# Depthwise-convolution taps spread over four engines, narrower attention products, weight pieces spread over the turns, and a q product issued one step earlier

**Trace summary.** How to read it: one execution, slowest core, us unless ns; L and a number is a source line. 1 busy time by engine, 2 the same in 40 slices (tenths; PEclk the granted TensorE clock), 3 DMA queues, 4 the chain that set the end, 5 groups by cost and what they waited for, 6 DMA issues and landing times.

```text
span 537.0 us, 10118 instructions; the slowest of 8 cores (529.8 to 537.0 us)
## 1 busy us (share of the span) xinstructions
PE 482.9 (90%) x3324; PEld 463.1 (86%) x3324; DVE 338.1 (63%) x921; ACT 313.5 (58%) x693; POOL 305.9 (57%) x408
## 2 busy tenths in 40 slices
PE   5479888888878889999999999999999999999991
PEld 3368777787778879999999999999999999999991
DVE  7588999999889783154464464455673755734333
ACT  3378889899779765543544543554545545455540
POOL 4986888887544413554654654654646546455541
PEclk9579999999899998999999999999999999999996
DMA  8452444443322413000020020020020200000000
GB/s 210 119 164 67 117 124 121 119 130 97 82 69 70 135 27 102 1 31 2 1 87 1 0 87 1 1 87 1 12 76 1 78 2 1 26 2 27 1 26 22
DMA packets 21204, 31.24 MB, mean 58 GB/s; under 512 B 2622, under 2 KB 11966, under 8 KB 21152
## 3 DMA queue, kind: packets, MB, share of 16 engines
q1 hardware_dynamic: 21152, 30.60, 20.2%
HBM read 16.48 MB, written 6.89 MB: 44 GB/s over the span
## 4 chain that ended last, share of the span: by engine, by line
PE 66%; DVE 18%; DMA 4%; issue 4%; ACT 3%; POOL 3%; SPq 1%; DVEq 0%; POOLq 0%; ACTq 0%
PE bank L597 27%; PE bank L610 26%; DVE conv L824 5%; DVE nscore L866 4%; PE bank L548 3%; PE bank L447 2%; PE bank L574 2%; DMA q_stack<-q_lo 2%; DVE x_in L890 1%; PE bank L485 1%; PE bank L577 1%; ACT prob L712 1%; DVE k_all L851 1%; DVE attended L880 1%; DMA wq<-in_wqkv 1%
## 5 line engine op out<-in xcount | busy, mean ns | idle before, releaser
L1095 POOL TENSOR_TENSOR k_room<-x_in,h_hi 128x392 fp32r<-128x392 f32 (+2 forms) x144 | 148.2, 1029 | 147.3 <-ACT x_in L753 143.6
L750 ACT ACTIVATE h_hi<-bank,vecs 128x392 fp32r<-128x392 f32 (+2 forms) x144 | 80.6, 560 | 161.4 <-PE bank L597 161.2
L597 PE MATMUL bank<-z_hi,w1h 128*128 128x392 f32 (+2 forms) x288 | 95.8, 333 | 1.2 <-DVE z_lo L972 1.1
L597 PE MATMUL bank<-z_lo,w1h 128*128 128x392 f32 (+2 forms) x288 | 94.0, 326 | 0.0
L597 PE MATMUL bank<-z_hi,w1l 128*128 128x392 f32 (+2 forms) x288 | 93.9, 326 | 0.0
L610 PE MATMUL bank<-h_hi,w2h 128*128 128x392 f32 (+2 forms) x288 | 93.6, 325 | 0.0
L610 PE MATMUL bank<-k_room,w2h 128*128 128x392 f32 (+2 forms) x288 | 93.5, 325 | 0.0
L610 PE MATMUL bank<-h_hi,w2l 128*128 128x392 f32 (+2 forms) x288 | 93.4, 324 | 0.0
L753 ACT ACTIVATE x_in<-bank,vecs 128x392 f32<-128x392 f32 (+2 forms) x144 | 79.6, 552 | 0.0
L515 PE MATMUL bank<-vt,probt 98*98 98x98 f32 x576 | 63.0, 253 | 0.0
L712 ACT ACTIVATE prob<-nscore,nmax 98x196 f32<-98x196 f32 x144 | 58.2, 455 | 3.8 <-DVE nmax L866 2.8
(11 more groups left out here) (109 smaller groups left out, 879.8 us busy)
## 6 DMA issues: line engine op xcount, KB each, us to landing
x_in<-in_xa SPq DMA_DIRECT2D x12, 294.0 KB, 4.6
k_room<-k_all SPq DMA_DIRECT2D x24, 147.0 KB, 2.5
proj_in<-relu_d SPq DMA_DIRECT2D x9, 392.0 KB, 3.6
relu_d<-relu SPq DMA_DIRECT2D x18, 147.0 KB, 2.9
q_stack<-q_hi SPq DMA_DIRECT2D x24, 98.0 KB, 2.0
y<-in_xr SPq DMA_DIRECT2D x4, 392.0 KB, 5.9
out<-r SPq DMA_DIRECT2D x4, 392.0 KB, 2.7
y<-in_xr SPq DMA_DIRECT2D x4, 336.0 KB, 3.4
```

What stands on the lines that cost most here:

```text
L597: mm = pe.matmul(hid[f % 2][:, 0:T], w[:, k, f * P:(f + 1) * P], x[:, k, :], start=n == 0, stop=n == 3 * KT - 1)
L750: act.activation(h_hi[:, b % HRING, 0:T], hid[f % 2][:, 0:T], ACT.Gelu, bias=col("b1", f)).then_inc(a_g, 1)
L1095: pool.tensor_tensor(h_lo[:, b % HRING, 0:T], h_f[b % 3][:, 0:T], h_hi[:, b % HRING, 0:T].bitcast(F32), ALU.subtract).then_inc(g_hl, 1)
```

**Old kernel.**

- median of 3 runs: 536.57 us
- the profiled execution's own time: 538.83 us
- span of its slowest core (core 3): 537.0 us
- spans of all cores: 529.8 to 537.0 us
- busy share of the span: TensorE, VectorE, ScalarE, GpSimd: 90%, 63%, 58%, 57%
- the last 336 us (MLP and norms): TensorE busy: 323.1 us

**Task.**

```python
def cascaded_attn(xw, Wqkv, bqkv, Wdw, bdw, Wproj, bproj, attn_bias):   # xw: windows of 14x14 pixels, 256 channels
    bias = attn_bias[:, BIAS_IDXS]
    chunks = jnp.split(xw, NH, axis=1)            # NH = 4 heads of 64 channels
    feats, feat = [], chunks[0]
    for i in range(NH):
        if i > 0:
            feat = feat + chunks[i]               # head i needs the result of head i - 1
        q, k, v = jnp.split(conv1x1(feat, Wqkv[i], bqkv[i]), [16, 32], axis=1)
        q = depthwise_conv_5x5(q, Wdw[i]) + bdw[i]     # 25 taps, padding 2
        attn = softmax(einsum('bcn,bcm->bnm', q, k) * SCALE + bias[i])      # 196 x 196
        feat = einsum('bdm,bnm->bdn', v, attn)
        feats.append(feat)
    return conv1x1(relu(concatenate(feats)), Wproj, bproj)

x = layernorm(src + windows_back(cascaded_attn(windows(src), ...)), norm1_w, norm1_b)
h = conv1x1(gelu(conv1x1(x, Wfc1, bfc1)), Wfc2, bfc2)                       # 256 -> 2048 -> 256
return layernorm(x + h, norm2_w, norm2_b)
```

**Change tried.** The taps are divided anew: VectorE 13 (6, 3 and 4 at k = -1, 0 and 1), GpSimd 6, ScalarE 3 products (one at each of k = -1, 0, 1), and the last three taps become TensorE products with diagonal matrices (`conv_sum`). ScalarE makes those matrices from an identity, anew for each head; it copies the summed products out of the bank with the convolution's bias (`copy_sum`), and GpSimd adds the copy between its fifth and sixth tap. The product of q is issued at the end of the step before, after that step's other TensorE work; `conv_sum` stands at the end of step k = -2, and the v product waits for `copy_sum`, as they share a bank. The attention products move 66 columns in place of 98, except in the last turn. GpSimd's weight pieces are 3 in the first turn, 1 in each of the next ten and 4 in the last, and their staging tiles and the load of the second residual are moved to suit. The identity is loaded earlier, into a zeroed 128x128 tile.

```diff
--- before.py
+++ after.py
@@ -89,16 +89,17 @@
-DVE_TAPS, POOL_TAPS = 15, 5
-TAPS_BY = {-1: 7, 0: 11, 1: DVE_TAPS}
-ACT_TAPS_AT = (-2, -1, -1, 0, 1)
+DVE_TAPS, POOL_TAPS, ACT_TAPS, PE_TAPS = 13, 6, 3, 3
+TAPS_BY = {-1: 6, 0: 9, 1: DVE_TAPS}
+ACT_TAPS_AT = (-1, 0, 1)
+SUM_AT = -1
+DIAG_AT = {0: (0,), 1: (1,), 2: (2,)}
 Q_SPLIT_AT = 3
-ACT_TAPS = len(ACT_TAPS_AT)
-POOL_ORDER = [("own", 0), ("own", 1)]
-for tap_number in range(max(POOL_TAPS - 2, ACT_TAPS)):
-    POOL_ORDER += [("act", tap_number)] if tap_number < ACT_TAPS else []
-    POOL_ORDER += [("own", tap_number + 2)] if tap_number + 2 < POOL_TAPS else []
-CONV_STEPS, POOL_STEPS = DVE_TAPS + 2, 2 * POOL_TAPS - 1 + ACT_TAPS
+PIECES_AT = [3] + [1] * (TURNS - 2) + [4]
+POOL_ORDER = [("own", 0), ("own", 1), ("act", 0), ("own", 2), ("act", 1), ("own", 3), ("act", 2), ("own", 4), ("sum", 0), ("own", 5)]
+CONV_STEPS, POOL_STEPS = DVE_TAPS + 2, 2 * POOL_TAPS + ACT_TAPS
 LN0 = UNITS - 8
@@ -126,10 +127,14 @@
+DIAGS = [1 + sum(a.head != b.head for a, b in zip(ALL_TURNS[:t], ALL_TURNS[1:t + 1])) for t in range(TURNS)]
...
     before = POOL_ORDER[:POOL_ORDER.index((kind, n)) + 1]
-    return sum(1 if k == "act" or m == 0 else 2 for k, m in before)
+    return sum(2 if k == "own" and m else 1 for k, m in before)
 def front_of(step):
@@ -180,7 +185,8 @@
         vecs = sb("vecs", [P, NVEC])
-        ident = sb("ident", [HALF, HALF])
+        eye = sb("eye", [P, P])
+        ident = eye[0:HALF, 0:HALF]
         small = sb("small", [P, 12])
...
         scrap = sb("scrap", [P, 1])
@@ -192,7 +198,10 @@
         conv_pool, tap = sb("conv_pool", [P, N]), sb("tap", [P, N])
-        tap_act = [sb(f"tap_act{b}", [P, N]) for b in range(2)]
+        tap_room = sb("tap_room", [P, 2 * N])
+        tap_act = [tap_room[:, 0:N], tap_room[:, N:2 * N]]
+        diag, conv_pe = sb("diag", [P, PE_TAPS, P]), sb("conv_pe", [P, N])
         q_hi, q_lo = (sb(n, [P, N], F32R) for n in ("q_hi", "q_lo"))
@@ -230,7 +239,9 @@
         both = lambda name, shape, dt=F32: [sb(f"{name}{w}", shape, dt) for w in (1, 2)]
-        tsum, tsum_hi, tsum_lo = both("tsum", [P, TM]), both("tsum_hi", [P, TM], F32R), both("tsum_lo", [P, TM], F32R)
+        tsum = sb("tsum1", [P, TM]), tap_room
+        tsum_hi, tsum_lo = both("tsum_hi", [P, TM], F32R), both("tsum_lo", [P, TM], F32R)
         vcol, rcol = both("vcol", [HALF, 4]), both("rcol", [HALF, 4])
...
         rdiag = [[sb(f"rdiag_{n}{w}", [HALF, TM], F32R) for n in ("hi", "lo")] for w in (1, 2)]
@@ -252,7 +263,7 @@
         s_wq, s_vec, s_wk, s_wv = sem("wq_loaded"), sem("vecs_loaded"), sem("wk_loaded"), sem("wv_loaded")
-        s_tab = sem("bias_ident_loaded")
+        s_tab = sem("bias_loaded")
         s_gate, v_gate = sem("sync_waited"), sem("vector_waited")
...
         g_split_hi, g_split = sem("weights_hi_done"), sem("weights_split")
@@ -269,6 +280,8 @@
         a_tap = sem("tap_product")
+        p_tap, a_dg, a_ps = sem("tap_sum"), sem("diag_made"), sem("tap_sum_copied")
+        s_eye0, s_eye = sem("eye_zeroed"), sem("ident_loaded")
         a_e, a_pt, a_r = sem("exp_done"), sem("probt_copied"), sem("relu_done")
...
         v_s, v_rs, v_n, v_f = sem("scores_read"), sem("sums_inverted"), sem("attended_scaled"), sem("feat_ready")
@@ -308,13 +321,13 @@
         PIECE = 512
-        stage = [t[:, 0:PIECE] for t in (*z, r, sq)]
+        stage = [t[:, 0:PIECE] for t in (z[1], r, sq2, y[1])]
         pieces = []
...
                 pieces.append((src[:, c:c + PIECE], fl[0][:, c:c + PIECE], fl[1][:, c:c + PIECE]))
-        PER_TURN = -(-len(pieces) // (TURNS - 3))
+        assert sum(PIECES_AT) == len(pieces)
...
         def _(sp):
@@ -384,13 +397,16 @@
+            await_(s_eye0, 1)
+            sp.dma_start(ident, ident_in[:, :]).then_inc(s_eye, 16)
+            sp.dma_start(eye[HALF:P, HALF:P], ident_in[0:P - HALF, 0:P - HALF]).then_inc(s_eye, 16)
             sp.dma_start(wk[:, :, :].rearrange("p a b -> p (a b)"), wqkv[:, QW:QW + HEADS * P]).then_inc(s_wk, 16)
...
             sp.dma_start(nbias[:, :, :, :].rearrange("p a b c -> p (a b c)"), bias[:, :]).then_inc(s_tab, 16)
-            sp.dma_start(ident[:, :], ident_in[:, :]).then_inc(s_tab, 16)
             load_x(2, 0)
-            for n in range(PER_TURN):
+            for n in range(PIECES_AT[0]):
                 load_piece(n)
...
                 if t.t == TURNS - 1:
@@ -408,16 +424,18 @@
                     load_x(t.g, t.head + 1)
-                for n in range(PER_TURN * (t.t + 1), min(PER_TURN * (t.t + 2), len(pieces))):
+                for n in range(sum(PIECES_AT[:t.t + 1]), sum(PIECES_AT[:t.t + 2])):
                     load_piece(n)
...
                     residual(0)
-                    residual(1)
...
+            await_(g_split, len(pieces))
+            residual(1)
             for c in range(NPAIRS + 1):
@@ -448,6 +466,13 @@
+            def conv_sum(t):
+                pe.wait_ge(a_q, t.t + 1)
+                pe.wait_ge(a_dg, PE_TAPS * DIAGS[t.t])
+                for n in range(PE_TAPS):
+                    mm = pe.matmul(front[:, 0:N], diag[:, n, :], tap_of(TAPS - PE_TAPS + n), start=n == 0, stop=n == PE_TAPS - 1)
+                mm.then_inc(p_tap, 1)
...
                 if t.chunks0 + n == 0:
@@ -463,7 +488,7 @@
                 if n == 0:
-                    pe.wait_ge(a_q, t.t + 1)
+                    pe.wait_ge(a_ps, t.t + 1)
                 else:
...
                 for p in range(CHUNK_PAIRS[n]):
@@ -487,7 +512,7 @@
                 if unit == 0:
-                    pe.wait_ge(s_tab, 32)
+                    pe.wait_ge(s_eye, 32)
                 pe.wait_ge(a_e, unit + 1)
@@ -512,8 +537,9 @@
                         to, v = MIX_T + DV * (2 * half + h), DV * (4 * p + 2 * n + h)
-                        mm = pe.matmul(mix[pair % 2][0:HALF, to:to + MOVED], probt[unit % 2][:, h, HALF * n:HALF * (n + 1)],
-                                       v_flat[t.t % 3][:, v:v + MOVED], start=n == 0, stop=n == 1)
+                        w = MOVED if t.t == TURNS - 1 else DV
+                        mm = pe.matmul(mix[pair % 2][0:HALF, to:to + w], probt[unit % 2][:, h, HALF * n:HALF * (n + 1)],
+                                       v_flat[t.t % 3][:, v:v + w], start=n == 0, stop=n == 1)
                 mm.then_inc(p_o, 1)
             def turn_back(pair):
@@ -611,12 +637,11 @@
+            q_product(ALL_TURNS[0])
             for s in range(FIRST_STEP, LAST_STEP):
...
                     scores(s + SCORES_LEAD)
-                if t and k == Q_AT:
-                    q_product(t)
                 if t and k in K_AT:
...
                 if t and k in V_AT:
@@ -627,6 +652,11 @@
                     turn_back((s - TURN_LAG) // 2)
+                if t and k == Q_AT:
+                    conv_sum(t)
+                nt, nk = front_of(s + 1)
+                if nt and nk == Q_AT:
+                    q_product(nt)
                 if s in LN0_PROJ:
...
                 if s in LN0_STATS:
@@ -666,6 +696,19 @@
+            def diagonal(t, n):
+                if t.t == 0 and n == 0:
+                    act.wait_ge(s_eye, 32)
+                    act.wait_ge(s_setv, 1)
+                elif n == 0:
+                    act.wait_ge(p_tap, t.t)
+                act.activation(diag[:, n, :], eye[:, :], ACT.Copy, scale=col("dw", t.head * TAPS + TAPS - PE_TAPS + n)).then_inc(a_dg, 1)
+            def copy_sum(t):
+                act.wait_ge(p_tap, t.t + 1)
+                act.activation(conv_pe[:, :], front[:, 0:N], ACT.Identity, bias=col("bdw", t.head)).then_inc(a_ps, 1)
...
                 if n == 0 and t.t == 0:
@@ -752,12 +795,16 @@
+            for n in range(PE_TAPS):
+                diagonal(ALL_TURNS[0], n)
             for s in range(FIRST_STEP, LAST_STEP):
...
                     copy_q(t)
+                if t and k == SUM_AT:
+                    copy_sum(t)
                 if t and k in K_AT:
...
                 if t and k in V_AT:
@@ -765,6 +812,8 @@
                         tap_product(t, n)
+                for n in DIAG_AT.get(k, ()) if t and t.t + 1 < TURNS and DIAGS[t.t + 1] > DIAGS[t.t] else ():
+                    diagonal(ALL_TURNS[t.t + 1], n)
                 if 0 <= s - TRANSPOSE_LAG < UNITS:
...
                 b, p = pair_of(s)
@@ -784,6 +833,7 @@
         def _(dve):
+            dve.memset(eye[:, :], 0.0).then_inc(s_eye0, 1)
             dve.memset(mean_f[:, :], 1.0 / C).then_inc(s_set, 1)
...
             dve.memset(qpad[:, :, :], 0.0).then_inc(s_set, 1)
@@ -814,9 +864,7 @@
                     out, w = conv[k % 2][:, :], col("dw", t.head * TAPS + k)
-                    if k == 0:
-                        ins = dve.tensor_scalar(win(out), tap_in_psum(k), w, col("bdw", t.head), ALU.mult, ALU.add)
-                    elif k == 1:
+                    if k < 2:
                         ins = dve.tensor_scalar(win(out), tap_in_psum(k), w, None, ALU.mult)
@@ -828,10 +876,10 @@
                 dve.wait_ge(v_conv, done)
```

(11 more changed lines are left out.)

**Estimate beforehand.** VectorE, busy 13.36 us of a 14.3 us attention turn, and the chains it waits for were taken as the bound. +0.4 us a turn over ten turns, +4 us, and +1 us at the start gave 536.6 + 5 = 541.6 us, range 527 to 553.

**After the run.** The edit cost 6.5% of the run time.

The changed kernel takes 570.71 us (median of 5 runs, 570.32 to 571.96) where the kernel before takes 536.57: the ratio is 1.065, with a 95% interval of 1.0634 to 1.0672. It is 6.5% slower. One execution of the kernel before, 574 us with one die's cores at a lower clock, is left out of the ratio.

A forecast was written before the change was run, and what follows sets the result against it.

The forecast's parts named there:

- Two taps fewer: VectorE in an attention turn: two taps at 0.35 us removed, 0.7 us less work a turn.
- the forecast's main step: GpSimd's list in a turn: 3.7 us of work behind ScalarE's third tap product, which takes back VectorE's gain.
- The MLP stage stayed: MLP stage: TensorE's and not touched by the change, so only the attention turn counts.
- The four weight pieces of the last turn: GpSimd at the end of attention: the pieces should be done before the first norm needs GpSimd.
- the sum of a turn: Attention turn of 14.3 us: +0.8 for GpSimd, -0.6 for the q product, +0.2 for diagonals, so +0.4 us.
- +0.8 us for GpSimd: Attention turn: GpSimd ends 11.0 us after VectorE's first tap, where VectorE's read stands at 10.27 us.
- +0.2 for the diagonal products: TensorE ahead of scores and k product: diagonals cost about 1.16 us, narrower attention products give part back, 0.2 us charged.
- 7.3 had been forecast: Attention turn: ScalarE's last tap product ends 7.3 us after VectorE's first tap with two taps fewer, 8.03 before.
- -0.6 forecast, for the q product issued earlier: VectorE ahead of its first tap: the earlier q product ends a wait of 0.60 us a turn.
- the forecast's +1 us at the start: Start of attention: the first turn waits for the diagonals and GpSimd's longer list, about +1 us.
- The slower end named in the prediction: Attention turns: all 1.16 us of diagonals delays scores and k product, 14 us in ten turns, 551 us; slower by over 2%: 0.22.

**Why the prediction was wrong.**

The prediction forecast 541.6 us, 527 to 553, and most likely no change beyond 2%. The kernel took 570.7 us.

**The main cause.** The changed kernel is slower because of the order of GpSimd's list (`POOL_ORDER`, its taps and additions in a turn): two taps of its own and TensorE's sum, 3.7 us of work with the addition that begins it, stand behind ScalarE's last tap product, and VectorE waits for the end. With that list alone put in an order that leaves one addition behind the product, the kernel took 536.8 us in place of 570.7, and 536.3 us for the kernel before beside it. The kernel before, given nothing but a list that ends late, took 548.5 us in place of 536.5. The greater part of the price is TensorE's clock: VectorE's wait leaves TensorE idle for 1.7 to 1.85 us in a turn, and in 58 of 64 turns the granted clock was then below full, against none of 64 with the early list. A late turn at full clock took 15.12 us, the mean of the eight was 17.2.

**What was right.** Two taps fewer took VectorE from 13.36 to 12.70 us busy in a turn. That GpSimd would take the gain back was the forecast's main step, with the right six instructions at the right length: 3.7 us forecast, 3.78 measured (119.37 to 123.15). The MLP stage stayed (334.8 and 335.1 us). The four weight pieces of the last turn did end, at 219.2 us, well ahead of GpSimd's first work for the norm at 226.7 us.

**The step that failed** is the sum of a turn, and in it the clock, which had no term: a turn was added up as if TensorE kept its full clock, and in most turns it did not. The forecast was +0.4 us a turn; measured was +2.55 in the mean of eight turns (137.4/8 = 17.2 against 117.0/8 = 14.6). Each term is set here beside two turns of the changed kernel, one that kept the full clock (15.12 us) and one with the lower clock in it (16.80 us from one read of GpSimd's sum to the next). Six of the eight turns before took 14.27 us.

- From VectorE's first tap to its read of GpSimd's sum, 10.27 us before: the forecast was +0.8 us for GpSimd and +0.2 for the diagonal products. At full clock it was 11.33 us (162.43 to 173.76), +1.06, and ScalarE's last tap product ended 7.45 us after the first tap where 7.3 had been forecast: these terms were about right. With the lower clock at the start of the turn it was 11.94 us (111.31 to 123.25), +1.67. There the product ended 8.06 us after the first tap, as the diagonal products began 0.82 us behind that tap and not 0.23.
- From that read to the next first tap, 4.0 us before: -0.6 forecast, for the q product issued earlier. At full clock it was 3.79 us, -0.2, and the earlier product alone in the kernel before gave as little: 14.06 us a turn in place of 14.27. The forward product waits for the update of the features that VectorE makes in the same step, behind its read of GpSimd's sum, which the forecast had not looked up. With the lower clock it was 4.86 us (16.80 less 11.94), +0.86: the q product alone took 2.15 us there, instead of 1.16.
- So a late turn at full clock was +0.85 us, twice the forecast of +0.4. Ten such turns and the forecast's +1 us at the start would give about 546 us, an estimate that lies inside the range.
- The clock was the rest. In the slowest core the granted clock was below full in seven of the eight turns (0.80 to 0.91) and 1.00 in one. Behind one of the idle times it went from 1.00, while TensorE idled for 1.70 us, to a mean of 0.59 for 2.7 us, and the q product took 1.88 us there and up to 2.30 us in other turns. The mean of the eight turns, 17.17 us, is 2.05 us above the turn at full clock. Behind one idle time of 1.84 us the clock held for the whole turn; behind one of 1.70 us the q product still took 1.23 us and the clock fell right behind it.
- The start, forecast at +1 us, was +5.5 us up to the fourth q product: in the first turn alone VectorE waited 4.33 us for GpSimd, 2.63 us before.
- The stretch between the turns and the MLP had no term and was +6.1 us.

Eight turns of 15.12 us would be 121.0 us. Of the 20.4 us between 117.0 and 137.4 the lateness is then 4.0 us and the clock 16.4 us; of the 28.2 us between 137.4 and the 109.2 us of the kernel with the early list, 11.8 and 16.4. This split is an estimate from one full-clock turn; with 98 columns in all turns (561.3 us) three turns at full clock took 15.2 us each, which agrees.

**The diagonal products.** The slower end named in the prediction, 551 us by the diagonal products ahead of the scores (1.16 us more a turn), does not explain the loss: with the early list they are still there, ahead of the same scores, and the turn is 13.5 us. The time passed that end for another reason.

**The place of the q product** is not to blame, though TensorE's idle time stands right ahead of it. Put back behind the scores the changed kernel took 582.5 us, 12 us more: TensorE then idled 2.35 us ahead of the scores, which wait for a reading that VectorE also makes behind the late sum, and the q product came later still. Alone in the kernel before the forward product gained 1.8 us.

**The narrow products** had only to do with the clock. Undone alone they gave 9.5 us back (561.3 us) where TensorE was being kept idle; with GpSimd in time they made no difference (536.7 and 536.8 us). Under the late list 58 of 64 turns ran below full clock with 66 columns and 30 of 64 with 98. Why fewer columns make the fall more frequent was not tried.

**Where the gain of the early list went.** It shortens the eight turns by 7.8 us against the kernel before, and the total is the same. Its stretch from the last q product to the first MLP product is 40.1 us in place of 34.6, at clocks of 0.93 and 0.90 where the kernel before had 1.00. So nearly all of the 6.1 us lost there by the changed kernel stay, and are not the late list's. In it GpSimd waited 4.34 us for the load of the first projection input (1.73 us before), and four weight pieces are loaded and split there. No run took the pieces or that load out, so the cause of these 5.5 us is open.

The Trainium skill, "PSUM — Partial Sum Buffer", section "Engine vs sequencer instructions", says that the queues of ScalarE, VectorE and GpSimd are strictly first in, first out. The trace agrees: the feature update had its input from TensorE at 121.95 us and began at 124.33, behind VectorE's wait of 1.67 us and what stood between. The Trainium skill, "TensorE: Matmul & The Clock Gate", section "HAM oscillation — how this bites in real kernels", describes a loop in which each wait of TensorE is followed by products at the lower clock, once per round. This case shows the same form in most turns, not in each, and with a wait for another engine in place of one for a transfer: 1.7 us idle in a turn of 16.5 us, and a clock of 0.91 in it, but 1.00 in the turn of 15.12 us behind an idle time of 1.84.

**What to carry to other kernels.**

When work moves to an engine with slack, count what stands behind its last input from elsewhere, not its busy time: here GpSimd was busy 10.2 us of 16.5 and still set the turn, and the same work in another order was worth 34 us. A late read holds all that stands behind it in its engine's queue: here the feature update and the reading of the scores stood there, so TensorE idled 1.70 us with the q product in its new place and 2.35 us in its old one. So look up, for each wait of the busiest engine, what stands ahead of the release in the releasing engine's queue. And where TensorE is near full clock but not full of work, price a new idle time with the slower products behind it, not only with its own length.

**What was unexpected of the hardware.**

With idle times of 1.7 to 1.85 us of TensorE, once a turn, the changed kernel fell to the lower clock in most turns and not in all (58 of 64); the kernel before with a late list idled 1.51 us ahead of the scores in a turn and kept 1.00 in 60 of 64. Two VectorE operations with two 128x392 inputs each took 1.46 and 1.53 us in the kernel with the early list and 98 columns, where each began 0.2 to 0.3 us behind an instruction of GpSimd that split a weight piece, and 0.57 us each in the kernel before, where GpSimd was idle at that place, and in the changed kernel, where the pieces had just ended. In the kernel with the early list and 66 columns such an operation began 0.05 us ahead of GpSimd's half of a piece: it took 0.57 us, and GpSimd's took 1.65 us in place of 1.27 to 1.30. The Trainium skill, "SBUF — State Buffer", section "SBUF: two separate sides", says that VectorE and GpSimd share a port pair, which whichever starts first holds for its whole instruction, also against a VectorE operation with two SBUF inputs. The two long operations and GpSimd's long one fit that; no run isolates it.
